# Leaving out the zero products in the gaps of TensorE's scan periods

## What was changed

`hold_pace` and its call are left out. The other products with zeros, at the start of the kernel and ahead of each layer's scan, stay. Every other instruction is the same and in the same order. Per core, 24 products of 128 x 64 by 128 x 512 are gone.

```diff
-                def hold_pace():
-
-                    nc.tensor.matmul(P_y[0:DH, halves[1]], zeros[:], SW[:, 0:HALF], start=False, stop=False)
...
                     spread_c(pair + 3)
                     if j in SKIP_PAIRS:
                         add_skipped(SKIP_PAIRS.index(j))
-                    elif j + 2 != 2 * MS:
-                        hold_pace()
```

## The computation

```python
def _selective_scan(u, delta, A, Bm, Cm, D):
    ...
    def step(h, inp):
        ut, dt, bt, ct = inp
        dA = jnp.exp(dt[..., None] * A)
        h = dA * h + dt[..., None] * bt[:, :, None, :] * ut[..., None]
        y = jnp.sum(h * ct[:, :, None, :], axis=-1)
        return (h, y)
    ...
    return jnp.moveaxis(ys, 0, -1) + D[None, :, :, None] * u
```

## Baseline

| | |
|---|---|
| time, median of 3 | 665.78 us (663.21 to 687.35) |
| profiled execution: its own time | 665.52 us |
| its span, slowest core (core 7) | 663.7 us (658.2 to 663.7 over the cores) |
| granted TensorE clock, mean of core 7 | 0.931 |
| busy: PE, DVE, ACT, POOL | 82%, 81%, 74%, 56% |
| the zero products of L1623 on core 7 | 24 of them, x48 in the profile, 26.3 us |

### One profiled run, no edit

The page is one execution under the profiler, slowest core; times in us unless marked ns, Lnnn a source line. Parts: engine busy times, 40 slices in busy tenths (PEclk is TensorE's granted clock), DMA queues, the critical chain, the costliest instruction groups (busy, mean ns, idle before and its releaser), DMA issues.

```text
span 663.7 us, 7610 instructions; the slowest of 8 cores (658.2 to 663.7 us)
## 1 busy us (share of the span) xinstructions
PE 547.4 (82%) x2621; PEld 283.1 (43%) x2621; DVE 538.3 (81%) x568; ACT 490.9 (74%) x873; POOL 374.5 (56%) x186
## 2 busy tenths in 40 slices
PE   8988787768778886787778687998899998888986
PEld 3543434334333242444343443334598543333463
DVE  3789999999999586999999999975542765889755
ACT  4899878788885489788788889631366755999952
POOL 2799979699978067999897989813053000000000
PEclk9979897888798999887889889898989999999999
DMA  7057768965630005465463563100000130000000
GB/s 231 22 141 176 181 154 168 187 155 141 148 107 16 1 0 128 111 168 134 121 164 95 129 157 96 32 0 1 0 1 1 24 138 0 1 1 1 1 1 9
DMA packets 18007, 55.50 MB, mean 84 GB/s; under 512 B 3208, under 2 KB 5896, under 8 KB 17840
## 3 DMA queue, kind: packets, MB, share of 16 engines
q1 hardware_dynamic: 17968, 55.01, 34.0%
HBM read 44.35 MB, written 1.21 MB: 69 GB/s over the span
## 4 chain that ended last, share of the span: by engine, by line
PE 39%; ACT 33%; DVE 14%; issue 6%; POOL 5%; DMA 2%; SPq 0%; DVEq 0%; POOLq 0%; ACTq 0%
ACT fourth L794 14%; PE P_y L1470 6%; PE P_b L1586 5%; DVE prod L1146 5%; PE P_m L1586 4%; DVE state L1146 3%; ACT P_b L817 3%; ACT P_m L817 3%; PE P_b L1470 2%; PE P_y L1834 2%; ACT delta L1017 2%; PE P_c L1470 2%; PE P_b L1540 2%; ACT soft L1017 2%; DVE state L1155 2%
## 5 line engine op out<-in xcount | busy, mean ns | idle before, releaser
L794 ACT ACTIVATE fourth<-padded,b_turned 128x128 f32<-128x128 f32 x464 | 143.7, 390 | 13.3 <-PE P_b L1586 13.3
L609 POOL TENSOR_TENSOR prod<-prod,spare 128x1024 f32<-128x1024 f32 x44 | 103.1, 2363 | 15.7 <-DVE prod L1146 15.7
L1586 PE MATMUL P_m<-shared_weights,fourth 128*128 128x128 f32 x256 | 45.1, 333 | 57.0 <-ACT fourth L794 57.0
L1470 PE MATMUL P_y<-state,shared_weights 128*64 128x512 f32 x288 | 79.9, 677 | 8.7 <-DVE state L1155 7.7
L1146 DVE TENSOR_TENSOR_SCAN prod<-spare,P_m 128x1024 f32<-128x1024 f32 x32 | 73.0, 2283 | 7.9 <-ACT spare L817 4.8
L1146 DVE TENSOR_TENSOR_SCAN state<-P_m,fourth 128x1024 f32<-128x1024 f32 x32 | 72.8, 2276 | 6.4 <-issue 3.7
L1155 DVE TENSOR_TENSOR state<-state,P_c 128x1024 f32<-128x1024 f32 (+1 forms) x66 | 74.6, 1173 | 0.0
L1146 DVE TENSOR_TENSOR_SCAN prod<-spare,P_b 128x1024 f32<-128x1024 f32 x32 | 72.4, 2261 | 0.1
L1586 PEld LDWEIGHTS P_m<-shared_weights,fourth 128*128 128x128 f32 x256 | 35.7, 169 | 84.5 <-ACT fourth L794 80.9
L1146 DVE TENSOR_TENSOR_SCAN state<-P_b,nrm 128x1024 f32<-128x1024 f32 x30 | 68.1, 2271 | 2.0 <-POOL nrm L592 2.0
L1470 PE MATMUL P_y<-prod,shared_weights 128*64 128x512 f32 x288 | 69.7, 601 | 0.0
(11 more groups left out here) (344 smaller groups left out, 1100.6 us busy)
## 6 DMA issues: line engine op xcount, KB each, us to landing
spare<-bc_store SPq DMA_DIRECT2D x86, 256.0 KB, 4.3
fourth<-bc_store SPq DMA_DIRECT2D x42, 256.0 KB, 4.4
soft<-soft SPq DMA_DIRECT2D x18, 256.0 KB, 5.3
shared_weights<-in_shared_w SPq DMA_DIRECT2D x15, 239.5 KB, 7.2
lqhk<-delta SPq DMA_DIRECT2D x12, 256.0 KB, 5.2
delta<-gate_store SPq DMA_DIRECT2D x4, 512.0 KB, 8.4
delta<-delta SPq DMA_DIRECT2D x6, 256.0 KB, 6.1
delta<-in_pick_w SPq DMA_DIRECT2D x1, 1024.0 KB, 11.1
```

The source lines that it names most:

```text
L609: last = nc.gpsimd.tensor_tensor(place(pair, dh), place(pair, dh), slots[load % 3], ALU.mult)
L794: last = nc.scalar.activation(to, du, ACT.Identity, scale=b_turned[:, kk // 2, n:n + 1])
L1470: return nc.tensor.matmul(out[:, part], lhsT, rhs[:, part], start=start, stop=stop)
L1586: last = nc.tensor.transpose((P_m, P_b)[dh][:, b * 128:b * 128 + 128], turned_drive[:, dh, b * 128:b * 128 + 128], sw("ident"))
```

## Measured

The kernel needs nearly the same time, 0.49% more.

Without the zero products the kernel takes 669.25 us (median of 9, 665.20 to 685.52); in the same executions the kernel before takes 664.63 us. The ratio is 1.0049, 95% interval 1.0034 to 1.0064: slower by half a per cent, 3.3 us. Some executions are slower by 2 to 3.5%, with the cores of a die at a lower clock; ratios and means here leave those out. The profiled execution took 667.17 us.

What follows compares the result with a forecast made beforehand. In the scan loop the limit was taken to change between DVE and a chain through ACT and PE, about 11.2 us per period. Gain and clock cost summed as 665.8 - 2.5 + 3.5 = 666.8 us; forecast 667 us, range 660 to 677.

Steps and rivals of the forecast that it cites:

- The product is mostly in a gap: Scan loop: the fill, 1.07 us of PE per period, ends while PE still waits 0.58 to 3.71 us for ACT; removal gains nothing.
- A gain of 2 to 3 us at the layers' ends: Where PE is late, the chain of waits has the product three times, 1.00 us each; 2 to 3 us counted as gained.
- Slow turns, ten pairs, 17 us on PE: Scan loop: PE's clock falls after longer waits; ten slow pairs of P_m and P_b turns, 1.7 us longer each.
- A fifth of it reaches the period: Of 17 us on PE, 3 to 4 us pass through ACT's wait for P_b, mostly in a layer's first half.
- The strongest way to be over 2% slower: Every period's turns and sums go slow, and the cold clock reaches each layer's last joins and sums: about 682 us; chance 0.11.

## Looking back

### Why the prediction was right, and what its sum had wrong

The prediction was 667 us (660 to 677) and "within 2%"; the kernel took 669.25 us, 4.6 us more than before by the medians and 1.0049 (1.0034 to 1.0064) by the ratio. The range is 17 us wide and would have held many accounts. The sum itself put the net change at +1.0 us, and 3.3 us were measured.

**The cause.** Leaving out the zero products slows the kernel because TensorE's clock falls more often in the scan loops, and PE's work there, in the turns of the drives (the transposes of L1586) above all, takes longer. The mean granted clock went from 0.933 to 0.910, and the turns of both layers, averaged over the cores of one profile each, from 89.2 to 95.0 us. What shows that this matters is a row of six kernels, which differ in the number of zero products at the end of each of the ten earlier periods of a layer and of the last two. "Loops" are both layers' loops from the first scan to the last, averaged over the cores of one profile; "mean core" is the mean span of all cores and "slowest" the slowest core of each execution, both averaged over the executions:

| products, earlier / last two periods | clock | turns, us | loops, us | mean core, us | slowest, us | ratio to before |
|---|---|---|---|---|---|---|
| 0 / 0 (the kernel after) | 0.910 | 95.0 | 358.4 | 661.6 | 666.3 | 1.0049 |
| 1 / 0 | 0.930 | 90.9 | 357.6 | 658.8 | 661.2 | 0.9982 |
| 2 / 0 | 0.950 | 79.8 | 356.4 | 658.1 | 659.6 | 0.9955 |
| 0 / 1 | 0.911 | 97.6 | 359.4 | 662.1 | 664.7 | 1.0024 |
| 1 / 1 (the kernel before) | 0.933 | 89.2 | 357.5 | 660.2 | 663.0 | 1 |
| 2 / 2 | 0.957 | 77.2 | 356.1 | 660.1 | 662.2 | 0.9991 |

In the upper half, with none in the last two periods, each product added in the earlier ones raises the clock and shortens the turns, the loops and the kernel, although PE has more to do; the step from one to two is the weaker, with intervals that just touch (0.9968 to 0.9997 and 0.9938 to 0.9972). In the lower half turns and loops go the same way, and the last step brings no time, as it puts a second product at each layer's end too. That the loss goes through the clock rests on this order; no run changed the clock alone. How much of it comes by the turns and how much by PE's other work isn't separated either: the sums into P_y (L1470) also grew, from 156.1 to 160.6 us over the whole kernel.

**The product is mostly in a gap: right.** It stood ahead of waits of PE for ACT and taking it away there gave nothing: DVE's busy time in the loops is the same (347.4 and 347.6 us, averaged over the cores), and the waits of the P_m turns for ACT grew from 59.2 to 75.4 us, 16 us of the 27 that the products took.

**A gain of 2 to 3 us at the layers' ends: right in kind, too large.** The chain of waits named three products with 1.00 us each, and the prediction took nearly all of that as gain. Averaged over the cores, the stretch from the last scan to DVE's use of the last sums got 0.3 us shorter in each layer, 0.6 in all: PE then waits for DVE's last products, which stood just behind. With only the last two products of each layer left out, the kernel was 0.9982 of before (0.9968 to 0.9997), some 1.2 us, but a part of that arises in the stages behind the layers. A piece of 1.00 us on the chain is an upper bound of the gain; the next chain lay 0.3 us behind it.

**Slow turns, ten pairs, 17 us on PE: the direction right, the count too high.** The prediction read that PE is slow after a long wait and fast after a short one, and let every wait of over 2 us that gets 1 us longer turn slow. It set the two slow turns (at 171.69 and 173.45 us) beside clocks of 0.69 to 0.84 of windows in which they don't lie; over those two turns the clock was 0.50, the lower of its two levels. The trace after shows it isn't so simple (core 7):

```profile
55.58 0.70 PE L1470 MATMUL P_c<-parts,pick_bc 64*128 64x512 f32 x2 [2.40 <-ACT bc_rows L870]
57.25 1.97 PE L1586 MATMUL P_m<-shared_weights,fourth 128*128 128x128 f32 x8 [0.97 <-ACT fourth L794]
...
126.93 1.09 PE L1586 MATMUL P_m<-shared_weights,fourth 128*128 128x128 f32 x8 [3.62 <-ACT fourth L794]
127.86 1.66 PE L1586 MATMUL P_b<-shared_weights,fourth 128*128 128x128 f32 x8
129.45 2.95 PE L1470 MATMUL P_y<-state,shared_weights 128*64 128x512 f32 x8
```

After 0.97 us of waiting the turn is slow, with a wait of 2.40 us one instruction earlier; after 3.62 us it still starts fast, and the fall comes a microsecond later and strikes the sums (2.95 instead of 1.94 us). So a longer wait changes only some of the turns: averaged over the eight cores of the profiles, single turns of over 1.5 us rose from 26 to 33 of 64, and the turns in both loops from 89.2 to 95.0 us, 5.8 us and not 17. The Trainium skill ("TensorE: Matmul & The Clock Gate", section "HAM oscillation — how this bites in real kernels") describes a kernel whose PE waits for data in each tile, falls to the low rate and starts the next tile cold. The turn at 1.97 us is such a case; the one at 1.09 us after 3.62 us isn't, so here the tile after a wait may be either.

**A fifth of it reaches the period: about right, a little high, as far as the profiles tell.** Both loops grew by 0.8 us for 5.8 us of turns, a seventh. From the row with two products in the earlier periods to the row with none it is 2.0 us of 15.3 in the upper half of the table and 3.3 of 20.3 in the lower, an eighth and a sixth. With every transpose of the turns done twice, at a clock no lower, 31.6 of 61 us reached the loops, a half, and the kernel took 1.0555 times as long; but there the turns were long in every period, and DVE, busy nearly all of the loops before, came to wait. Where DVE is busy all the time, a slow turn has nobody to hold up. So the term of 3.5 us was too large, by its count, as the gain of 2.5 us was, and the two errors made up for each other in part: measured in the profiles they are 0.8 and 0.6 us. In these two profiled executions the mean core loses nothing (660.8 and 660.4 us), as the stages behind the layers happened to be 0.9 us shorter; its loss below is that of eight executions against 29.

**What the prediction did not weigh: the slowest of eight cores sets the time.** The mean core lost 1.3 us (660.2 to 661.6), close to the sum's +1.0, which is luck with two terms that were both several times too large; the slowest of each execution lost 3.4 us on average (663.0 to 666.3), and that is the metric. Each core has its own series of fast and slow turns: in one execution of the kernel after, core 1 finished in 656.2 us at a clock of 0.930 and core 4 in 665.4 us at 0.897. Of these 9.2 us, 5.4 lie up to the last sums of the second layer and 3.8 in the stages behind, whose instructions are the same. The standard deviation of the cores' spans rose from 2.1 to 3.1 us. With the last two products of each layer kept and the rest left out it was 2.2 us, at a clock of 0.911, so the lower clock by itself doesn't explain the spread. That kernel took 1.0024 of the time before, with only the last two left out it was 0.9982, and with all left out 1.0049: the parts don't add up, and why the cores get so uneven only when all are gone stays open. The profiled executions give a hint and no more: the time of the stages behind the layers has a standard deviation over the cores of 1.8 us with all left out, 1.3 before and 0.5 with only the last two kept. The span is also not a clean measure of what clock costs: a core that waits more idles TensorE more, so that a low clock can in part be an effect of a long span.

**The strongest way to be over 2% slower** was that every period goes slow, which would have given 682 us. It didn't come: 33 of 64 single turns were slow. In the second half of a layer a lower clock can cost nothing: from 188 to 199 us core 4's clock went from 0.84 to 0.75, with DVE busy for all of it. And late sums cost little: coming 1.07 us later in 26 periods, with the clock kept up, they made the kernel 0.5% slower (ratio 1.0051) for 28 us of PE work.

### What to carry to other kernels

Idle filler work on TensorE should be judged stage by stage: it pays where TensorE's result is waited for in a chain (here the turns, by the granted clock and by how long one turn takes), and costs where the next work of TensorE could already start (here each layer's last two periods, 0.3 us for each layer's end). Putting more of it in the first place and none in the second was worth 0.45%, where taking it all away cost 0.49%. On a metric of the slowest of several cores, compare the mean core as well: a change that makes the cores uneven costs more than its mean shows.

### What was not expected of the hardware

The fall of TensorE's clock doesn't follow from the wait just ahead: a turn took 1.97 us after a wait of 0.97 us, another 1.09 us after 3.62 us. The stages behind the loops, with the same instructions, take anything from 222.8 to 226.7 us on the cores of one execution, at mean clocks of 0.98 to 0.95, so that cores and executions can differ by more there than by the whole change. And the clock falls in a loop in which PE is busy for three quarters of the time: between 56 and 425 us, core 4, after, 278.1 of 369 us busy at a mean clock of 0.85, with single waits up to 4.69 us.
